# Image transformer kernel: accumulators in one bank, three shared banks, joined fills, other tick offsets

**Profiler page.** One profiled execution on the slowest core, in us unless ns is written; L12 is line 12 of the kernel. 1 busy time (PEld: TensorE's weight loads), 2 busy tenths in 40 slices (PEclk: granted clock), 3 DMA queues, 4 the chain that ended last, 5 costly groups with the idle time before them and its releaser, 6 DMA issues. The chain is left out here.

```text
span 5535.2 us, 99650 instructions
## 1 busy us (share of the span) xinstructions
PE 4201.7 (76%) x31045; PEld 2976.9 (54%) x31045; DVE 3540.1 (64%) x11340; ACT 2192.7 (40%) x5283; POOL 2356.6 (43%) x2960
## 2 busy tenths in 40 slices
PE   9588788788887881388885779777999999993460
PEld 8355555555555551244443469654666666662460
DVE  3666666666666665577774743477888888885332
ACT  1366666666666661255553546431111111110120
POOL 2232332333333221122220766664666666675547
PEclk9788988988889895588887889898999999995685
DMA  6322222222222220322224222222000000003332
GB/s 194 75 65 63 61 65 67 62 64 69 60 65 63 59 52 21 90 66 57 63 59 130 88 67 71 64 76 53 5 5 4 5 5 4 5 5 97 92 111 77
DMA packets 506465, 333.07 MB, mean 60 GB/s; under 512 B 263041, under 2 KB 465233, under 8 KB 503393
## 3 DMA queue, kind: packets, MB, share of 16 engines
q1 hardware_dynamic: 483489, 284.71, 20.0%
q0 software_dynamic: 20224, 41.00, 2.6%
q10 hardware_dynamic: 2240, 1.05, 0.1%
HBM read 208.37 MB, written 116.52 MB: 59 GB/s over the span
## 5 line engine op out<-in xcount | busy, mean ns | idle before, releaser
L594 DVE TENSOR_REDUCE vit_Mx<-vit_ps 128x2 f32<-128x394 f32 x1024 | 568.4, 567 | 456.5 <-PE vit_ps L350 420.1
L1713 PE MATMUL dil_ps<-dil_AT,dil_spread 128*128 128x274 f32 (+9 forms) x2496 | 704.7, 394 | 46.1 <-DVE dil_AV L1876 42.9
L518 POOL CAST vit_parts<-vit_qk 128x197 bf16<-128x197 f32 x256 | 82.1, 351 | 1264.3 <-ACTq L472 1224.3
L1775 POOL TENSOR_TENSOR dil_AV<-dil_AV 128x548 f32<-128x548 f32 (+8 forms) x288 | 402.2, 1397 | 459.3 <-DVE dil_AV L1876 454.8
L480 ACT ACTIVATE vit_PR<-vit_ps 128x394 f32<-128x394 f32 x1024 | 485.2, 498 | 269.6 <-PE vit_ps L363 231.6
L1713 PEld LDWEIGHTS dil_ps<-dil_AT,dil_spread 128*128 128x128 f32 x2496 | 425.6, 191 | 251.0 <-issue 133.1
L1876 DVE TENSOR_TENSOR dil_AV<-dil_ps,dil_vpad 128x274 f32<-128x274 f32 (+9 forms) x1248 | 473.9, 410 | 118.0 <-PE dil_ps L1713 103.3
L1844 DVE TENSOR_TENSOR dil_PR<-dil_q,dil_kpad 128x1096 f32<-128x1096 f32 (+5 forms) x416 | 459.9, 1125 | 3.5 <-ACT dil_kpad L1742 3.1
L350 PE MATMUL vit_ps<-vit_KS,vit_QS 96*128 96x197 bf16 x2048 | 368.7, 265 | 55.6 <-DVE vit_Mx L594 39.4
L594 DVE TENSOR_REDUCE att_Mx<-att_ps 128x1 f32<-128x274 f32 x768 | 314.4, 439 | 125.6 <-PE att_ps L350 99.7
L363 PE MATMUL vit_ps<-vit_QS,vit_KS 99*128 99x197 bf16 x2048 | 365.7, 265 | 28.5 <-PE vit_ps L397 9.4
(11 more groups left out here) (324 smaller groups left out, 9524.0 us busy)
## 6 DMA issues: line engine op xcount, KB each, us to landing
vit_scr<-vit_parts SPq DMA_DIRECT2D x128, 295.5 KB, 2.5
vit_QS<-vit_scr SPq DMA_DIRECT2D x768, 49.2 KB, 2.4
vit_KS<-vit_scr SPq DMA_DIRECT2D x768, 49.2 KB, 2.4
emb_XI<-in_x SPq DMA_DIRECT2D x16, 1182.0 KB, 8.5
att_scr<-att_parts SPq DMA_DIRECT2D x32, 411.0 KB, 2.8
att_QS<-att_scr SPq DMA_DIRECT2D x192, 68.5 KB, 2.7
att_KS<-att_scr SPq DMA_DIRECT2D x192, 68.5 KB, 3.1
moe_xs<-moe_zs SPq DMA_DIRECT2D x152, 64.0 KB, 1.8
```

The source lines that it names most:

```text
L594: e.tensor_reduce(Mx[:, g, ts[0]:ts[-1] + 1, h], SB[b][:, 0:JW].rearrange("p (t k) -> p t k", k=T), AX.X, ALU.max).then_inc(sfree[b], 1)
L1713: e.matmul(BB[j % BBS][:, c:T], spread[:, FOUR * gr + slot, :], AT[:, g % 2, s, c:T], start=True, stop=True).then_inc(b_ready, 1)
L1775: e.tensor_tensor(pairs[:, :, 0, c:T], pairs[:, :, 0, c:T], pairs[:, :, 1, c:T], ALU.add)\
```

**Old kernel.**

- time, median of 3: 5527.72 us
- profiled execution: time, span: 5537.36 us, 5535.2 us
- TensorE matmul busy: 4201.7 us (76%)
- VectorE busy: 3540.1 us (64%)
- ScalarE busy: 2192.7 us (40%)
- GpSimd busy: 2356.6 us (43%)

**Computes.**

```python
for i in range(4):
    y = layernorm(h, ln1_w[i], ln1_b[i])
    qkv = (y @ qkv_w[i] + qkv_b[i]).reshape(B, NTOK, 3, HEADS, hd)
    q, k, v = qkv.transpose(2, 0, 3, 1, 4)
    attn = softmax(einsum('bhnd,bhmd->bhnm', q, k) * scale, axis=-1)
    o = einsum('bhnm,bhmd->bhnd', attn, v).transpose(0, 2, 1, 3).reshape(B, NTOK, DIM)
    h = h + (o @ proj_w[i] + proj_b[i])
    y = layernorm(h, ln2_w[i], ln2_b[i])
    y = gelu(y @ fc1_w[i] + fc1_b[i], approximate=False)
    h = h + (y @ fc2_w[i] + fc2_b[i])
```

**Change tried.** In vit (`wide`) the two accumulators of the attention output share bank 4, at columns 0 and 256, and the small stages rotate over three banks. The two halves of qk and of o are filled into one bank, with one signal, and the copy of the accumulators (OS) and the division (RD, ON) are each one pass over both halves. fc1 too fills one bank with both halves; the GELUs remain two instructions with one release. Most consumers of a small stage are moved 1 to 3 ticks later against their producers, in att too; att keeps two banks and one bank for each half. The core of the diff:

```diff
-    LAST_STATS = FIRST_ST + J + PV_LAG + 8
+    LAST_STATS = FIRST_ST + J + PV_LAG + 10
-                put(at - PER + 16, "z", k, g, 0)
+                put(at - PER + 19, "z", k, g, 0)
                 put(at, "yT", k, g, 0)
-                put(at + 1, "qk", k, g, 0)
-                put(at + 2, "v", k, g, 0)
-                put(at + 6, "split", k, g, 0)
-                put(at + 8, "stack", k, g, 0)
+                put(at + 2, "qk", k, g, 0)
+                put(at + 3, "v", k, g, 0)
+                put(at + 7, "split", k, g, 0)
+                put(at + 9, "stack", k, g, 0)
-                put(r + FIRST_S + (g + 1) * Jb + 2, "m", k, g, 0)
+                put(r + FIRST_S + (g + 1) * Jb + 3, "m", k, g, 0)
                 put(end - 1, "os", k, g, 0)
-                put(end + 1, "o", k, g, 0)
-                put(end + 4, "oT", k, g, 0)
-                put(end + 6, "proj", k, g, 0)
+                put(end + 2, "o", k, g, 0)
+                put(end + 5, "oT", k, g, 0)
+                put(end + 8, "proj", k, g, 0)
-                    put(end + 8, "statsC", k, g, 0)
-                    put(c + 3 + 2 * g, "z2", k, g, 0)
-                    put(c + 6 + 3 * g, "y2T", k, g, 0)
+                    put(end + 10, "statsC", k, g, 0)
+                    put(c + 5 + 3 * g, "z2", k, g, 0)
+                    put(c + 9 + 4 * g, "y2T", k, g, 0)
-            put((k - 1) * PER + 12, "rsqrt", k, 0, 0)
+            put((k - 1) * PER + 14, "rsqrt", k, 0, 0)
...
-    needs = {"yT": 1, "qk": 2, "v": 1, "m": 1, "o": 2, "oT": 1, "proj": 1, "y2T": 1, "fc1": 2, "fc2": 1}
+    two = 1 if wide else 2
+    NGB = 3 if wide else 2
+    needs = {"yT": 1, "qk": two, "v": 1, "m": 1, "o": two, "oT": 1, "proj": 1, "y2T": 1, "fc1": 1, "fc2": 1}
-            use[ev, k, g, i] = (uses % 2, uses // 2)
+            use[ev, k, g, i] = (uses % NGB, uses // NGB)
...
-        SB, OB, GB = banks[0:4], banks[4:6], banks[6:8]
+        SB, GB = banks[0:4], banks[8 - NGB:8]
+        OB = [banks[4][:, 0:T], banks[4][:, 2 * P:2 * P + T]] if wide else [banks[4][:, 0:T], banks[5][:, 0:T]]
...
     TensorE, qk (o likewise, with at = (2 * t + x) * P):
-                            bank, done = bank_of(e, (ev, k, g, x))
-                            e.matmul(bank[:, 0:T], Wqk[:, lw, x * P:(x + 1) * P], yT[:, g, :],
-                                     start=True, stop=True).then_inc(done, 1)
+                            if x < two:
+                                bank, done = bank_of(e, (ev, k, g, x))
+                            at = x * T if wide else 0
+                            mm = e.matmul(bank[:, at:at + T], Wqk[:, lw, x * P:(x + 1) * P], yT[:, g, :],
+                                          start=True, stop=True)
+                            if x == 1 or not wide:
+                                mm.then_inc(done, 1)
...
     ScalarE, os:
-                        for x in range(2):
-                            a = e.activation(OS[:, x, :], OB[x][:, 0:T], ACT.Identity)
+                        if wide:
+                            a = e.activation(OS[:, :, :], banks[4].rearrange("p (x t) -> p x t", x=2)[:, :, 0:T],
+                                             ACT.Identity)
...
     ScalarE, fc1 (TensorE's two matmuls likewise fill one bank):
+                        bank, free = filled(e, (ev, k, g, 0))
                         for x in range(2):
-                            bank, free = filled(e, (ev, k, g, x))
-                            e.activation(hid[:, g, x, :], bank[:, 0:T], ACT.Gelu,
-                                         bias=colsA[:, lw, 6 + x:7 + x]).then_inc(free, 1)
-                        b, n = use[ev, k, g, 1]
+                            a = e.activation(hid[:, g, x, :], bank[:, x * T:(x + 1) * T], ACT.Gelu,
+                                             bias=colsA[:, lw, 6 + x:7 + x])
+                        a.then_inc(free, 1)
+                        b, n = use[ev, k, g, 0]
...
     VectorE, o:
+                        if wide:
+                            bank, free = filled(e, (ev, k, g, 0))
+                            o4 = bank[:, :].rearrange("p (i s) -> p i s", s=SLOT)
+                            linked(e.reciprocal(RD[:, :], o4[:, :, HD]))
+                            e.tensor_tensor(ON[:, g, :, :].rearrange("p t (i d) -> p (t i) d", d=HD), o4[:, :, 0:HD],
+                                            RD[:, :].unsqueeze(2).to_broadcast([P, 8 * nt, HD]), ALU.mult)\
+                                .then_inc(free, 1)
```

More of the change, by code:

```diff
@@ L91, in attention_phase @@
     FIRST_ST = PER + (4 if wide else 14)
-    LAST_STATS = FIRST_ST + J + PV_LAG + 8
-    assert not mlp or 2 * PER + 12 > LAST_STATS
+    LAST_STATS = FIRST_ST + J + PV_LAG + 10
+    assert not mlp or 2 * PER + 14 > LAST_STATS
     def order_of():
@@ L187, in attention_phase @@
         OS = sb("OS", [P, 2, T])
-        RD = sb("RD", [P, 2, nt, 4])
+        RD = sb("RD", [P, 8 * nt])
         ON = sb("ON", [P, G, nt, P])
@@ L203, in attention_phase @@
         banks = [ctx.enter_context(nc.psum_tensor(f"{tag}_ps{i}", [P, 512], F32)) for i in range(8)]
-        SB, OB, GB = banks[0:4], banks[4:6], banks[6:8]
+        SB, GB = banks[0:4], banks[8 - NGB:8]
+        OB = [banks[4][:, 0:T], banks[4][:, 2 * P:2 * P + T]] if wide else [banks[4][:, 0:T], banks[5][:, 0:T]]
         scr = nc.dram_tensor(f"{tag}_scr", (G, P, 2, 3, T), BF16).ap()
-        gready = [signal(f"gready{i}") for i in range(2)]
-        gfree = [signal(f"gfree{i}") for i in range(2)]
+        gready = [signal(f"gready{i}") for i in range(NGB)]
+        gfree = [signal(f"gfree{i}") for i in range(NGB)]
         z_ready = signal("z_ready")
@@ L387, in _ @@
                                 at = t * T if wide else 0
-                                mm = e.matmul(OB[h // 4][SLOT * (h % 4):SLOT * (h % 4 + 1), 0:T],
+                                mm = e.matmul(OB[h // 4][SLOT * (h % 4):SLOT * (h % 4 + 1), :],
                                               VA[:, q, g, t, h, :], PR[:, (k * J + i) % SLOTS, at:at + T],
@@ L394, in _ @@
                         for x in range(2):
-                            bank, done = bank_of(e, (ev, k, g, x))
+                            if x < two:
+                                bank, done = bank_of(e, (ev, k, g, x))
                             for t in range(nt):
[L397 to L401, removed]
+                                at = (2 * t + x) * P if wide else t * P
+                                mm = e.transpose(bank[:, at:at + P], OS[:, x, geo.start[t]:geo.start[t] + P],
+                                                 ident[:, :])
+                            if x == 1 or not wide:
+                                mm.then_inc(done, 1)
+                        e.wait_ge(done, use[ev, k, g, two - 1][1] + 1)
                         e.sem_inc(o_turned, 1)
@@ L417, in _ @@
                         e.wait_ge(y2T_ready, u + 1)
+                        bank, done = bank_of(e, (ev, k, g, 0))
                         for x in range(2):
-                            bank, done = bank_of(e, (ev, k, g, x))
-                            e.matmul(bank[:, 0:T], W1[:, lw, x * P:(x + 1) * P], y2T[:, g, :],
-                                     start=True, stop=True).then_inc(done, 1)
+                            mm = e.matmul(bank[:, x * T:(x + 1) * T], W1[:, lw, x * P:(x + 1) * P], y2T[:, g, :],
+                                          start=True, stop=True)
+                        mm.then_inc(done, 1)
                     if ev == "fc2":
@@ L466, in _ @@
                         for x in range(2):
-                            bank, free = filled(e, (ev, k, g, x))
-                            e.activation(qk32[:, g, x, :], bank[:, 0:T], ACT.Identity,
-                                         bias=colsA[:, lw, x:x + 1]).then_inc(free, 1)
-                        b, n = use[ev, k, g, 1]
+                            if x < two:
+                                bank, free = filled(e, (ev, k, g, x))
+                            at = x * T if wide else 0
+                            a = e.activation(qk32[:, g, x, :], bank[:, at:at + T], ACT.Identity,
+                                             bias=colsA[:, lw, x:x + 1])
+                            if x == 1 or not wide:
+                                a.then_inc(free, 1)
+                        b, n = use[ev, k, g, two - 1]
                         e.wait_ge(gfree[b], n + 1)
@@ L486, in _ @@
                             e.wait_ge(o_turned, u)
-                        for x in range(2):
-                            a = e.activation(OS[:, x, :], OB[x][:, 0:T], ACT.Identity)
+                        if wide:
+                            a = e.activation(OS[:, :, :], banks[4].rearrange("p (x t) -> p x t", x=2)[:, :, 0:T],
+                                             ACT.Identity)
+                        else:
+                            for x in range(2):
```

(12 more changed lines are left out.)

**Forecast.** The prediction took TensorE as the nearest limit in vit, busy 1482.90 of 1850 us. From 5528 us it took 85 for waits and 45 for the clock, about 5398, and predicted 5400 us, range 5290 to 5490.

**After the run.** Run time went down by 4.3%.

The kernel after takes 5292.1 us (5289.6 to 5297.2, 4 runs) beside 5528.3 us before: 236 us less, ratio 0.957, 95% interval 0.956 to 0.959. Its profiled execution has a span of 5295.4 us.

What follows compares the result with a forecast made beforehand.

Steps and rivals of the forecast that it cites:

- Which waits would go: TensorE in vit: bank waits before the maxima's transposes go almost whole, 97.6 us; accumulators' copy and qk eviction waits halve, 46 us.
- Half of it counted, 85 us: TensorE's waits in vit: 166 us in 1850 removable, half counted because in-order engines meet again elsewhere: 85 us.
- The clock and the busy time, 45 us: TensorE's clock in vit: 24% of the stage at 1.2 GHz costs up to 220 us; a fifth goes, 45 us.
- The later ticks count for something: Before vit's head transposes: one copy in place of two and one tick more take half of the 70.3 us wait.
- The strongest other way: ScalarE's burst meets joined fills that release it later; TensorE stops 1 us longer a round, clock falls oftener: 5575 us; slower 0.08.
- att unchanged: The att layer still has two banks and changes only by ticks: no gain.

**Why the prediction came out as it did.**

The kernel gained 236 us where the forecast's sum had 130. The measured 5292.1 us lies inside the range of 5290 to 5490 us by 2 us, at its fast end: the direction was right, the size about half.

The main cause of the 236 us is that TensorE's small stages found a free bank sooner, through the third bank above all. Every engine walks one list of events in order, so a matmul that waits for a bank holds up all scores behind it. Before, two banks rotated over all small stages, and qk, o and fc1 took both. With a third rotating bank alone, won by putting both accumulators into one bank, the kernel took 5317.9 us beside 5534.4. With qk, o and fc1 each in one bank of two, and nothing else but the passes that this joins and the shared accumulator bank, it took 5363.4 us. Both at once, with the old offsets, gave 5271.9 us beside 5535.9. The two together give 264 us where their single gains add up to 387, so the gains overlap. Sharing the accumulators' bank was not run by itself; with it on both sides of the comparison, the third bank took off 93 us with the old offsets and 84 us with the new ones.

The gain came in two parts. TensorE's idle time in vit fell by 63 us, from 368.2 to 305.5, and its busy time by 160 us, from 1502.1 to 1342.0. With the third bank alone these are 78 and 131 us, with the joins alone 61 and 104 us. The forecast's two terms, 85 us for waits and 45 us for the clock, stand against these two.

**Which waits would go: right for the place, a third in size.** The forecast was that the maxima's transposes would stop waiting for banks that GELU and the fc2 addition held, 97.6 us in 1600 us of vit, almost whole, and that the waits for the accumulators' copy and for the qk evictions would halve. At those places all of these are gone. But fc1 and fc2 now wait for banks that the same two hold, 48.4 and 16.9 us over as many rounds, so 32 of the 97.6 us went in all. With the third bank alone the maxima's transposes no longer waited for a bank either, and 63.0 us were left before the yT and y2T transposes. With the joins alone 97.8 us of waits for GELU's and the fc2 addition's banks were still there, so these waits don't explain the joins' gain, and no run took the joined fills apart from the joined passes.

**Half of it counted, 85 us: somewhat too much.** The forecast took half of its 166 us (83, rounded to 85) because engines in order meet again elsewhere. They did: TensorE's idle time in vit fell by 63 us. What came was the wait for GELU's bank before fc1, 45.0 us for the DMA of the split keys and 70.2 us for the exponentials.

**The clock and the busy time, 45 us: far too small.** This is the term that failed in size. The forecast let the busy time fall by the clock alone, with a fifth of the time at 1.2 GHz to go and 220 us as the price of all of it. The mean granted clock in vit went from 0.88 to 0.93, and so the time at the lower level from about 449 to 231 us, nearly half. With 576 extra matmuls put into the three long pauses of each round of the kernel before, the clock rose to 0.97, the kernel's own matmuls took 142 us less, and the kernel became 82 us faster although it did more. So a pause is paid twice: once as idle time and again in the slow matmuls behind it. An estimate by proportion puts 0.05/0.09 of 142 us, 79 us, on the clock in the change itself, about 50 us of it after the waits that come back (89 of 142 stayed with the extra matmuls). These 50 us are near the forecast's 45 by luck: its share of the clock's time was too low, and its price too high, since 9 of the 12 points came back with the extra matmuls and vit became 89 us shorter, not 166.

The other half of the 160 us is busy time that the forecast put at nothing. For the qk matmul, whose mean fell from 446 to 371 ns, fewer records at the lower clock (87 of 504 in place of 210 of 500) make about 54 of the 75 ns; the rest is there at the full clock too (354 and 338 ns). One part of that rest can be seen: the head transposes of an image that a wait for a bank cut in two were busy for 0.82 us, uncut for 0.60 us, both at the full clock. The uninterrupted stretches of matmuls in vit fell from 775 to 548, and 227 times 0.22 us is 50 us, an estimate from that one pair of groups in a trace that models the ends of matmuls. With the new offsets alone the clock stayed at 0.88, the stretches fell from 775 to 594, and the busy time fell by 30 us, where the same estimate gives 40. No run kept the groups as they were while the clock went, so how the 160 us divide is an estimate and not shown.

The Trainium skill, "TensorE: Matmul & The Clock Gate", section "A second HAM failure mode: psum-queue depth-cycling", describes a kernel whose TensorE idles briefly between groups of matmuls as PSUM banks are cycled, often enough that its clock swings between the two levels. The trace agrees: in the kernel before no wait for a bank or for the accumulators' copy was longer than 2.6 us, and the clock in vit averaged 0.88.

**The later ticks count for something: wrong.** The forecast put half of the wait for the accumulators' copy, 35 us, on one copy in place of two and one tick more. The one copy took nothing from it: with the old offsets the wait was 67.9 us with the joins alone and 70.6 us with the third bank too. With the offsets alone that wait of 2.6 us a round did go, but the kernel took 5524.2 us beside 5535.9, since the idle time came back as other waits, for banks most of all. With banks and joins in place, the old offsets give 5271.9 us, ratio 0.952 (0.951 to 0.954), and the new ones ratio 0.957 (0.956 to 0.959): the offsets cost about 27 us. One part of that is seen. "split" and "stack" moved a tick later while the scores that read what they load did not, and TensorE's matmuls wait 45.0 us for this DMA, beside 0.5 us with the old offsets. The waits for exponentials are 70.2 beside 12.8 us.

**The strongest other way, joined fills that let TensorE stop longer at ScalarE's burst: not the outcome.** The wait exists, 48.4 us before fc1, once in each of 26 rounds, but with the joins alone the kernel gained 171 us. ScalarE's idle time before the qk eviction is 81.9 us in 1400 us after, beside 50.3 us in 1600 before. The joined halves don't explain this rise: with the same joins and the old offsets it is 30.3 us in 1400.

The Trainium skill, "PSUM — Partial Sum Buffer", section "PSUM bank collisions raise a hardware error", asks that engines be kept apart by bank and quadrant, or more simply by bank, and not by address, which is why a joined fill has one signal for both halves. No run here shows such a collision.

**att unchanged: not settled.** It took 652.8 us beside 661.0. But it took 649.4 to 656.2 us in all six experiments, four of which leave its offsets as they were, so the 8 us aren't the offsets'; there is one profile of each kernel, and the cause stays open.

**What to carry to other kernels.**

Where engines walk one list in order, count how many banks the small stages need between a fill and its release, and try the next bank before tuning the order: a bank got by packing two half-used accumulators into one was worth 216 us here, new offsets alone 12. When a pause of TensorE comes once a round, read the granted clock behind it, and price the pause by both. When a producer moves later, look whether what reads it through a DMA moves too: here it didn't, and the wait for that DMA went from 0.5 to 45.0 us.

**What the runs showed of the hardware.**

Useless matmuls made the kernel faster: 18 more a round, 150 us of busy time, raised the mean granted clock in vit from 0.88 to 0.97 and took 82 us off the whole, and the pauses they filled were of about 2 us each.

One copy of both accumulators, 128x394, took 499 ns where two of 128x197 took 330 ns each; one reciprocal and one multiplication over both halves took 255 and 424 ns where the two of each took 198 and 291 ns. This freed VectorE and ScalarE, which the forecast held to lie off the path; no run took these passes apart from the joined fills, so what they brought isn't shown.
